# Attention scores of two heads at a time: bf16 parts over 102 rows become fp32r parts over 54 rows in two row tiles

**Profile.** The page is one execution under the profiler, slowest core; times in us unless marked ns, Lnnn a source line. Parts: engine busy times, 40 slices in busy tenths (PEclk is TensorE's granted clock), DMA queues, the critical chain, the costliest instruction groups (busy, mean ns, idle before and its releaser), DMA issues. The chain is left out here.

```text
span 2579.7 us, 43324 instructions
## 1 busy us (share of the span) xinstructions
PE 2444.1 (95%) x13794; PEld 1173.9 (46%) x13794; DVE 1705.2 (66%) x1975; ACT 1480.8 (57%) x2820; POOL 88.8 (3%) x145
## 2 busy tenths in 40 slices
PE   8799999999999988999999999999799999999998
PEld 4333333333333313333333333332288888888886
DVE  6688888877887606888887787884154355435542
ACT  4246666676777683666667677777544333433342
POOL 0000000000000000000000000000000000000000
PEclk9789999999999997999999999999899999999999
DMA  8760001004100003100100201020220000000000
GB/s 250 224 158 28 28 28 28 28 18 122 47 28 28 3 10 104 55 28 28 28 1 28 78 26 38 5 87 5 107 86 8 25 33 30 11 24 33 8 8 9
DMA packets 98007, 123.93 MB, mean 48 GB/s; under 512 B 12704, under 2 KB 75552, under 8 KB 97824
## 3 DMA queue, kind: packets, MB, share of 16 engines
q1 hardware_dynamic: 83680, 85.64, 11.8%
q0 software_dynamic: 9536, 27.53, 3.2%
q10 hardware_dynamic: 4608, 8.39, 0.9%
HBM read 76.17 MB, written 45.09 MB: 47 GB/s over the span
## 5 line engine op out<-in xcount | busy, mean ns | idle before, releaser
L534 DVE TENSOR_REDUCE chunk_max<-max_psum 128x1 f32<-128x1024 f32 (+5 forms) x1120 | 1247.5, 1158 | 368.0 <-PE max_psum L431 193.3
L508 ACT ACTIVATE probs<-score_psum 128x512 f32<-128x512 f32 (+3 forms) x2304 | 1150.9, 564 | 589.4 <-PE score_psum L443 326.1
L427 PE MATMUL max_psum<-Ks,Qs 100*128 100x512 bf16 (+3 forms) x2304 | 673.0, 373 | 57.3 <-DVE chunk_max L534 34.0
L443 PE MATMUL score_psum<-Qs,Ks 102*128 102x512 bf16 (+3 forms) x2304 | 704.1, 365 | 17.2 <-ACT probs L508 15.6
L459 PE MATMUL y_psum<-probs,Vs 128*32 128x512 f32 (+3 forms) x4608 | 576.1, 572 | 7.1 <-DMA Vs<-v_ones_dram 5.7
L427 PEld LDWEIGHTS max_psum<-Ks,Qs 100*128 100x128 bf16 x2304 | 180.1, 99 | 523.2 <-DVE chunk_max L534 259.6
L443 PEld LDWEIGHTS score_psum<-Qs,Ks 102*128 102x128 bf16 x2304 | 216.4, 98 | 431.8 <-ACT probs L508 263.4
L819 PE MATMUL hid_psum<-hid_hi,w_late 128*128 128x512 f32 x1024 | 406.5, 397 | 0.0
L819 PE MATMUL hid_psum<-hid_lo,w_late 128*128 128x512 f32 x1024 | 404.5, 395 | 0.0
L967 DVE TENSOR_TENSOR hid_lo<-full_f,hid_hi 128x512 fp32r<-128x512 f32 x192 | 134.9, 702 | 270.9 <-ACT hid_hi L887 269.9
L885 ACT ACTIVATE full_f<-hid_psum,scales 128x512 f32<-128x512 f32 x128 | 88.2, 689 | 311.6 <-PE hid_psum L819 287.1
(11 more groups left out here) (68 smaller groups left out, 1124.9 us busy)
## 6 DMA issues: line engine op xcount, KB each, us to landing
parts_dram<-parts SPq DMA_DIRECT2D x32, 384.0 KB, 4.3
Qs<-parts_dram SPq DMA_DIRECT2D x192, 64.0 KB
Ks<-parts_dram SPq DMA_DIRECT2D x192, 64.0 KB, 3.3
w_stage<-ffn_w_dram POOLq DMA_DIRECT2D x22, 512.0 KB, 3.8
ffn_w_copy_dram<-w_stage POOLq DMA_DIRECT2D x22, 512.0 KB, 3.4
v_ones_dram<-v_ones SPq DMA_DIRECT2D x32, 256.0 KB, 4.8
Vs<-v_ones_dram SPq DMA_DIRECT2D x32, 256.0 KB, 5.1
yT_dram<-acc ACTq DMA_DIRECT2D x32, 256.0 KB, 2.1
```

What stands on the lines that cost most here:

```text
L427: mm = nc.tensor.matmul(max_psum[:, r % 2, at:at + w], q_block, Ks[0:QK_ROWS, p, (8 * c + b) // SUB, first + h, 0:w], start=True, stop=not ...
L443: mm = nc.tensor.matmul(out, Ks[0:ROWS, p, s // SUB, j, (s % SUB) * P:(s % SUB + 1) * P], Qs[0:ROWS, tb, j, skip:TB], start=True, stop=not ...
L508: nc.scalar.activation(probs[:, e % PSLOTS, 0:TB - skip], score_psum[:, e % SLOTS, 0:TB - skip], ACT.Exp).then_inc(exp_done, 1)
L534: nc.vector.reduce_max(chunk_max[:, tb, first:first + heads, u, c], max_psum[:, r % 2].rearrange("p (h k) -> p h k", h=heads)[:, :, 0:bloc ...
```

**Timings so far.**

- median of 3 runs: 2580.0 us (2577.97 to 2580.73)
- profiled execution: span 2579.7 us
- first reduction of a maximum / last copy of sums starts: 110.99 us / 1848.3 us
- TensorE (PE) busy in the span: 2444.1 us, 95%
- PE weight loads (PEld): 1173.9 us, 46%
- VectorE (DVE): 1705.2 us, 66%
- ScalarE (ACT): 1480.8 us, 57%
- GpSimd (POOL): 88.8 us, 3%
- ACT idle ahead of the exps (2304 of them): 589.4 us
- DVE idle ahead of the reductions (1120 of them): 368.0 us

**Task.**

```python
qkv = x @ W_attn + b_attn                       # x: 4096 x 256
att = einsum('bhtd,bhsd->bhts', q, k) / sqrt(16)
att = att + (alibi + causal) * slopes           # -inf where s > t; slopes 2**-1 .. 2**-16
y = einsum('bhts,bhsd->bhtd', softmax(att), v)
x = layernorm(x + y @ W_proj + b_proj)
h = silu(x @ w1.T * s1) * (x @ w2.T * s2)       # w1 .. w3 are ternary
h = gelu(h @ h1.T * t1); h = gelu(h @ h2.T * t2)
out = layernorm(x + h @ w3.T * s3)
```

**Modification.** q and k are split into two fp32r parts and three products of parts are stacked: 3 x 16 rows, four ALiBi rows and two rows of the maximum, 54 in all. Two heads lie at partitions 0 and 64 of the same tile, and their matmuls are issued one after the other, each in its own row tile and its own PSUM bank. The exp takes both heads (two banks) in one instruction, from two buffers. A ring entry now fills one bank (up to 512 keys of one head, or two short ones), with three such banks. The diagonal mask of the score pass moves to GpSimd, which puts zeros into the exponentials; that of the maxima stays on TensorE, in two parts. The loop over groups is written out, and the copy of the feed-forward weights moves from GpSimd's queue to SyncE's.

```diff
-Q_PART = (0, 0, 1, 0, 2, 1)
-K_PART = (0, 1, 0, 2, 0, 1)
+Q_PART = (0, 0, 1)
+K_PART = (0, 1, 0)
+HALF = 64
...
-                        nc.vector.tensor_sub(rest[:, m % 2], full[:, m % 2], parts[:, m, 0]).then_inc(step_done, 1)
...
-                        nc.vector.tensor_copy(parts[:, m, 1], rest[:, m % 2]).then_inc(step_done, 1)
...
-                        nc.vector.tensor_sub(parts[:, m, 2], rest[:, m % 2], parts[:, m, 1]).then_inc(parts_ready, 1)
+                        nc.vector.tensor_sub(parts[:, m, 1], full[:, m % 2], parts[:, m, 0].bitcast(F32)
+                                             ).then_inc(parts_ready, 1)
...
-            for c in range(chunks[tb]):
+            for c in range(tb + 1):
                 for u in range(SUB):
-                    blocks = min(8, SUB * tb + u + 1 - 8 * c)
-                    heads = 4 if blocks <= 2 else 2 if blocks <= 4 else 1
-                    for j in range(0, 4, heads):
...
+                    blocks = SUB if c < tb else u + 1
+                    for slots in ((0, 1),) if blocks <= 2 else ((0,), (1,)):
+                        for half in range(2):
...
+                            ring.append(("unit", (g, tb, u, slots, half, c, blocks, last)))
...
-        max_psum = ps("max_psum", [P, 2, 2 * TB], F32)
-        score_psum = ps("score_psum", [P, SLOTS, TB], F32)
+        max_psum = ps("max_psum", [P, RINGS, TB], F32)
+        score_psum = ps("score_psum", [P, 2, 2, TB], F32)
...
+                    m = k - CHUNK_AT
+                    if 0 <= m < CHUNKS:
...
+                        sp.dma_start(w_stage[:, m % 2], dram["ffn_w"][m]).then_inc(chunk_loaded, DMA)
...
+                for n, slot in enumerate(slots):
+                    at = n * (TB // len(slots))
+                    mm = nc.tensor.matmul(max_psum[:, r % RINGS, at:at + w], Qs[rows, tb, slot, u * P:(u + 1) * P],
+                                          Ks[rows, g % 2, c, slot, 0:w], start=True, stop=not diag)
+                    for part in range(2 if diag else 0):
+                        mm = nc.tensor.matmul(max_psum[:, r % RINGS, at + w - P + HALF * part:at + w],
+                                              mask_rows[all_rows, part], mask_cols[all_rows, part, HALF * part:P],
+                                              start=False, stop=part == 1)
...
-                if diag:
-                    mm = nc.tensor.matmul(out[:, 0:P], future[:], ident[:], start=False, stop=True)
+                pe.wait_ge(exp_done, 2 * n + slot + 1)
+                for half in range(2):
+                    rows = slice(HALF * half, HALF * half + ROWS)
+                    mm = nc.tensor.matmul(score_psum[:, slot, half, 0:TB - skip],
+                                          Ks[rows, g % 2, s // SUB, slot, (s % SUB) * P:(s % SUB + 1) * P],
+                                          Qs[rows, tb, slot, skip:TB], start=True, stop=True)
                 mm.then_inc(scores_ready, 1)
...
+                for slot in range(2):
+                    score_pair(n, slot)
+                    if slot == 0 and n >= LAG:
+                        weigh(n - LAG)
+                    if n or slot:
+                        for r in ring_at[2 * n + slot]:
+                            ring_entry(r)
...
+                    nc.scalar.activation(probs[:, at:at + 2, 0:TB - skip], score_psum[:, slot, :, 0:TB - skip],
+                                         ACT.Exp).then_inc(exp_done, 1)
...
+                pool.wait_ge(exp_done, 2 * n + 4)
+                nc.gpsimd.affine_select(probs[:, first:first + 4, 0:P], probs[:, first:first + 4, 0:P],
+                                        pattern=[[0, 4], [1, P]], compare_op=ALU.is_ge, fill=0.0, base=0,
+                                        channel_multiplier=-1).then_inc(masked, 1)
```

More of the change, by code:

```diff
@@ L44, with load_constants @@
 BEYOND_F32R = 0xFFF
[L47 to L52, removed]
-    for p in range(2):
[L54 to L59, removed]
+def load_constants(sp, dram, shared, QK_ROWS):
+    sp.dma_start(dram["alibi_k_rows"], dram["alibi_k"]).then_inc(shared.alibi_copied, DMA)
+    sp.dma_start(dram["alibi_q_rows"], dram["alibi_q"]).then_inc(shared.alibi_copied, DMA)
+    sp.dma_start(shared.ident_f[:], dram["ident_f"]).then_inc(shared.const_loaded, DMA)
+    sp.dma_start(shared.mask_rows[:], dram["mask_rows"]).then_inc(shared.const_loaded, DMA)
+    sp.dma_start(shared.mask_cols[:], dram["mask_cols"]).then_inc(shared.const_loaded, DMA)
+    sp.wait_ge(shared.alibi_copied, 2 * DMA)
+    rows = dram["alibi_k_rows"].rearrange("r (n t) -> r n t", t=TB)
+    for p in range(2):
+        for half in (0, HALF):
+            for slot in range(2):
+                sp.dma_start(shared.Ks[half:half + ALIBI, p, :, slot].bitcast(F32), rows).then_inc(shared.const_loaded, DMA)
+                sp.dma_start(shared.Ks[half + QK_ROWS:half + QK_ROWS + 2, p, :, slot].bitcast(F32), rows[2:4]
+                             ).then_inc(shared.const_loaded, DMA)
+CONST_DMAS = 3 + 2 * 2 * 2 * 2
 def project(nc, dram, T, C, H, shared):
@@ L208, in _, with plan @@
                     pool.dma_start(xT[:, u], x_src[2 * i + u]).then_inc(x_loaded[u], DMA)
-def plan(NT, SUB):
-    LEAD = 3
-    steps = [(p, tb, s) for p in range(2) for tb in range(NT) for s in range(SUB * (tb + 1))]
+def plan(NT, SUB, G):
+    LEAD = 4
+    steps = [(g, tb, s) for g in range(G) for tb in range(NT) for s in range(SUB * (tb + 1))]
     first_step = [n for n, (_, _, s) in enumerate(steps) if s == 0] + [len(steps)]
-    chunks = [-(-SUB * (tb + 1) // 8) for tb in range(NT)]
     ring, late = [], []
-    for p in range(2):
+    for g in range(G):
         for tb in range(NT):
-            for c in range(chunks[tb]):
+            for c in range(tb + 1):
                 for u in range(SUB):
-                    blocks = min(8, SUB * tb + u + 1 - 8 * c)
-                    heads = 4 if blocks <= 2 else 2 if blocks <= 4 else 1
-                    for j in range(0, 4, heads):
[L232 to L236, removed]
+                    blocks = SUB if c < tb else u + 1
+                    for slots in ((0, 1),) if blocks <= 2 else ((0,), (1,)):
+                        for half in range(2):
+                            if late and late[0][0] == len(ring):
+                                ring.append(("turn", late.pop(0)[1]))
+                            last = (c, u, slots[-1], half) == (tb, SUB - 1, 1, 1)
+                            ring.append(("unit", (g, tb, u, slots, half, c, blocks, last)))
+            late.append((len(ring) + 4, NT * g + tb))
     ring.append(("turn", late.pop(0)[1]))
@@ L242, in plan @@
     for kind, what in ring:
-        work.append(work[-1] + (65 + 133 * what[4] * what[6] if kind == "unit" else 150))
+        work.append(work[-1] + (65 + 133 * len(what[3]) * what[6] if kind == "unit" else 300))
     for n, (_, tb, s) in enumerate(steps):
         share = min(1.0, (SUB * (tb + 1) - s) / SUB)
-        for j in range(4):
-            time_of.append(time_of[-1] + (900 + 900 * share) * (0.35 if j == 1 else 0.65 / 3))
-    due = [(4 * (first_step[k] - LEAD), ring.index(("turn", k)) + 1) for k in range(2 * NT)]
+        for half in range(2):
+            time_of.append(time_of[-1] + 300 + 700 * share)
+    due = [(2 * (first_step[k] - LEAD), ring.index(("turn", k)) + 1) for k in range(G * NT)]
     ring_at, r, done = [], 0, 0.0
-    for quarter in range(4 * len(steps)):
+    for at_half in range(2 * len(steps)):
         start = r
[L253 to L256, removed]
+        r = max([r] + [entries for at, entries in due if at <= at_half])
+        ahead = [(work[entries] - max(done, work[start])) / (time_of[at] - time_of[at_half])
+                 for at, entries in due if at > at_half]
+        done = max(done, work[r]) + max(ahead, default=0.0) * (time_of[at_half + 1] - time_of[at_half])
         while r < len(ring) and work[r + 1] <= done + 1e-3:
@@ L259, in plan @@
         ring_at.append(range(start, r))
-    if len(ring) % 2:
-        ring.append(("none", 0))
-        ring_at[-1] = range(ring_at[-1].start, len(ring))
     assert ring_at[-1].stop == len(ring)
-    return steps, first_step, chunks, ring, ring_at
+    return steps, first_step, ring, ring_at
 def attention(nc, dram, T, C, H, F, shared):
@@ L274, in attention @@
     ROWS = QK_ROWS + 2
-    steps, first_step, chunks, ring, ring_at = plan(NT, SUB)
-    NSTEP, NTILE, NRING, NTB = len(steps), 4 * len(steps), len(ring), 2 * NT
-    SLOTS = 3
+    steps, first_step, ring, ring_at = plan(NT, SUB, G)
+    NSTEP, NRING, NTB = len(steps), len(ring), G * NT
+    RINGS = 3
     PSLOTS = 12
     LAG = 2
-    assert NTILE % SLOTS == 0 and NTILE % PSLOTS == 0 and NRING % 2 == 0 and ROWS <= P
+    assert ROWS <= HALF
     with ExitStack() as ctx:
@@ L326, in attention, with load_k @@
         block = ctx.enter_context(nc.Block())
+        CHUNKS = dram["ffn_w"].shape[0]
+        CHUNK_AT = 2
+        assert CHUNK_AT + CHUNKS + 1 < NTB
```

(142 more changed lines are left out.)

191 lines of the change are left out of this document (81 added, 110 removed).

**Predicted.** The prediction took VectorE as the next limit: 1365 us of reductions, 60 for small steps and chunks, about 80 for the slow start, plus 4 to 5% waits, gave 1570 us of attention instead of 1738; total 2410 us, range 2320 to 2530.

**Effect.** Slower: a run takes 6.3% more time than it did.

The changed kernel takes 2748.4 us (median of 5 runs, 2729.9 to 2778.5), against 2580.0 us before: ratio 1.0635, 95% interval 1.0587 to 1.0682. It is slower by 168 us; the forecast was 2410 us, 170 us faster.

What follows compares the result with a forecast made beforehand.

Steps and rivals of the forecast that it cites:

- TensorE sets that pace: Attention stage before the change: TensorE limits each full step, some 2.7 us before masks and waits; ScalarE and VectorE mostly wait.
- Row tiles run side by side: Attention matmuls: two row tiles expected to overlap like the product with V's column tiles, a pair taking 0.23 to 0.35 us.
- A full step then needs about 2.2 us: TensorE in a full attention step: 1.0 + 4 x 0.3 us, or 1300 us of the stage with masks.
- ScalarE 1100 us, VectorE 1365 + 60: Attention stage: ScalarE some 1100 us with half its instructions; VectorE 1365 us for reductions, 60 for small steps and weight chunks.
- VectorE as the next limit: Attention stage: VectorE's work sets the new pace; with 4 to 5% of waits the stage takes about 1570 us instead of 1738.
- Dropping two VectorE steps in the projection gives a few us: Projection: two VectorE steps fewer were to save a few us.
- The feed-forward stage stays: Feed-forward stage after attention: its time was expected not to change.
- The way to the slower side: Attention: row tiles do not overlap, more mask matmuls, one-bank entries add waits; about 2640 us, chance of slower 0.15.

**Why the prediction was wrong.**

The main cause of the measured outcome is TensorE's clock. In the attention stage it fell from 0.98 to 0.85 of full speed, about 550 us at 1.2 GHz instead of 77; the runs tie this to the rows of the array that the score matmuls fill, 54 instead of 102. Steps that ran at the full clock in both kernels took 2.82 us on average instead of 2.87; the 119 steps that touched 1.2 GHz in the changed kernel alone took 150 us more in all, of the 181 us by which the profiled execution is longer. Most of the rest are the later starts of the attention and feed-forward stages, 8 and 26 us.

That rows alone can take the clock was shown on the kernel before: with 54 rows instead of 102, nothing else in its code changed, the stage ran at 0.50 and the kernel took 4050 us instead of 2580. In the changed kernel, ten more rows in each half (zeros on q's side), with the same matmuls in the same order, brought the clock to 0.93 and the time to 2687 us; steps at the full clock in both took 2.81 us in either kernel, and steps that went from 1.2 GHz to the full clock fell from 4.23 to 2.77 us, 0.35 us for each us at 1.2 GHz. With 22 rows the clock was 0.50 and the time 3644 us. Four useless matmuls over all 128 rows in every step brought the clock to 0.97 and cost about as much as they gave (2752 us): 81 us more in steps at the full clock in both, 109 us less in steps that left 1.2 GHz.

Rows are not the only thing that moves the clock. With 54 rows as they are, but reductions that read half of the columns, so that TensorE waits less, it was 0.94. How much of the fall to 0.85 is due to rows and how much to waits was not separated.

Point by point:

- "TensorE sets that pace", at about 2.7 us a step: right, 2.83 in an undisturbed stretch.
- Row tiles run side by side: right. Two score matmuls end 0.40 us after the pair starts. With both heads on the same rows a step at 1.2 GHz took 5.57 us instead of 4.58.
- "A full step then needs about 2.2 us" of TensorE: too low. With half of the reductions' work taken away, TensorE's own list takes 2.46 us (the 2.68 us step less 0.22 of waiting), since matmuls do not always meet a partner for the other row tile.
- ScalarE 1100 us, VectorE 1365 + 60: right for ScalarE, 1101 us in the stage, and near for VectorE, 1369. The 1.04 ns a column and 0.11 us fixed do not follow from the two numbers that the prediction names for them, 1175 ns for 1024 columns and 686 for 512 (these give 0.96 ns and 0.20 us); the measured 622 ns of busy time for 512 columns lie nearer to what it used, 642 ns, than to 686.
- VectorE as the next limit "with 4 to 5% of waits": wrong, and this step lost the gain: the forecast had such a step at about 2.6 us (four reductions of 0.62 us and the waits). At the full clock VectorE waits 0.45 us in a step of 2.93, 15%. With three single banks, TensorE's fourth matmul for the maxima needs the bank of the first; it waits in order until that one is reduced, and behind that wait stand a score pair and the product with V. An undisturbed step came out at 2.93 us, no shorter than the 2.83 of before, although the matmuls for the scores run two at a time. With the reductions reading half of the columns the step was 2.68 us and the kernel took 2496 us, in part by the higher clock.
- The clock: not in the sum at all, and this turned no gain into a loss. The sum took every matmul's cost from the kernel before at the full clock, where the matmuls that it read fill 100 to 128 rows of the array, and had no term for a lower level.
- "Dropping two VectorE steps in the projection gives a few us": wrong in sign. The parts are larger, 512 KB instead of 384 KB a block, and ScalarE waits 38.1 us for their stores, instead of 2.3; the attention stage starts 8 us later.
- "The feed-forward stage stays": right once it runs (-1 us). Its start is 26 us later: its first loads now stand behind the whole attention stage on SyncE's queue, and the first rows of y are asked for at 2004 us, after the last step, where the kernel before asked at 1686 us. On the same queue a weight chunk stands behind the next group's loads, which stops VectorE and then TensorE twice for 25 us; with the chunk ahead and the weights loaded earlier the stops were 13 us each and the kernel took 2706 us.
- The way to the slower side: named as row tiles that do not overlap, at 2640 us. They overlap, so it came by another way; and with both heads on the same rows, so without overlap, the kernel took 4100 us at a clock of 0.50: that estimate held the clock at its full level too.

Trainium skill, "TensorE: Matmul & The Clock Gate", section "What's actually happening": the clock is set by how busy TensorE has recently been. The traces agree only in part: around the two 25 us stops the clock is low (693 to 741 us and 1157 to 1205 us, the second time from 10 us before TensorE stops), but with one row tile it was 0.50 through 1000 us in which TensorE's records show 1000 us of work. Busy in the records is not enough here; the rows in use count.

**What to carry to other kernels.**

A smaller contraction saved no TensorE time by itself here, and it cost the clock: when a change empties rows of the array, look at the granted clock of that stage, and price its matmuls at both levels. Rows of zeros that round the contraction up cost no matmul time here (2.81 us a step with and without them), and gave back part of the clock, for a start 27 us later. When an engine gets much faster inside an in-order loop, follow the loop through the buffers once (who frees the bank, what stands behind that wait in the list) before taking the next engine's busy time for the new pace.

**What the runs showed of the hardware.**

The granted clock of the attention stage against the rows that the score matmuls use. Each row is a run; the rows of the array are not all that differs between them, and none of them shows where between its rows the clock turns.

| score matmuls | rows | granted clock in the stage | TensorE busy in the stage |
|---|---|---|---|
| bf16, one after the other (before) | 100, 102 | 0.98 | 1656 of 1738 us |
| bf16, one after the other | 52, 54 | 0.50 | 3195 of 3209 us |
| fp32r, one after the other | 52, 54 | 0.50 | 3175 of 3222 us |
| fp32r, two row tiles | 20, 22 each | 0.50 | 2740 of 2766 us |
| fp32r, two row tiles (after) | 52, 54 each | 0.85 | 1705 of 1885 us |
| fp32r, two row tiles, reductions over half of the columns | 52, 54 each | 0.94 | 1510 of 1617 us |
| fp32r, two row tiles, ten of the rows zeros on one side | 62, 64 each | 0.93 | 1577 of 1786 us |

The product with V, over 128 rows, is the same in all of them. A TensorE that is busy from end to end can stand at half its clock (0.50 at 1000 of 1000 us busy); rows that multiply zeros on one side raised the clock like others (0.85 to 0.93); and at the same rows it differed with how the matmuls were spaced (0.85 and 0.94).
